# Attention stage unrolled, weighted values in three bursts a group, small work moved from VectorE to ScalarE and GpSimd

### What does this kernel compute?

```python
h = einsum('bhid,oi,od->bho', x, weighted_sum, weight)      # 512 image tokens
h = concatenate([h, txt], axis=1)                           # 640 tokens
xn = layernorm(h)
# causal attention, 16 heads of 16
Q, K, V = split(xn @ Wq.T + bq), split(xn @ Wk.T + bk), split(xn @ Wv.T + bv)
weights = softmax(where(causal, Q @ K.T / 4, -inf))
h = h + merge(weights @ V) @ Wo.T + bo
h = h + moe_attention(layernorm(h))                         # 16 experts; not touched here
```

### Which lines change?

The attention loop is written out. The weighted values are split at query 320 instead of 512, and come in three bursts a group instead of six. VectorE keeps the first step of the cut (the minimum of the two maxima of the last tile) and the division. The four other steps of the cut, the low half and the residual add go to GpSimd, which reads them from SBUF; ScalarE makes the copies out of PSUM that this takes (`at_full`, `added`). GpSimd's additions to values and h are spread over the heads.

```diff
-        PV = {(0, 1): (0, (0,)), (1, 0): (0, (1,)), (1, 1): (0, (2, 3)),
-              (2, 1): (1, (0, 1)), (3, 0): (1, (2, 3)), (3, 1): (1, (4,))}
+        PV = {(0, 1): (0, (0, 1, 2)), (1, 1): (1, (0, 1)), (3, 0): (1, (2, 3, 4))}
...
-            step(1, 1, True, True, True)
-            with eng.Fori(1, B // 2 - 1) as i:
-                step(2 * i, 0, True, True, True)
-                step(2 * i + 1, 1, True, True, True)
-            step(B - 2, 0, True, True, True)
+            for b in range(1, B - 1):
+                step(b, b % 2, True, True, True)
...
+            def low_half(n):
+                pool.wait_ge(at_high, 2 * n + 2)
+                nc.gpsimd.tensor_tensor(at_lo[:], at_full[:], at_hi[:].bitcast(F32), ALU.subtract).then_inc(at_low, 1)
+            def attended(n, s, t):
+                pool.wait_ge(proj_out, n + 1)
+                pool.wait_ge(h_ready, n + 1)
+                nc.gpsimd.tensor_tensor(h[:, s, t], h[:, s, t], added[:, n % 2], ALU.add).then_inc(h2_done, 1)
+            def cut(m, g):
+                src = neg_max[:, (g + 1) % 2, :, 0:NT]
+                pool.wait_ge(piece_done, CUTS * m + 1)
+                if m:
+                    pool.wait_ge(max_turned, m)
+                nc.gpsimd.tensor_copy(max_piece[:, 0], src).then_inc(piece_done, 1)
+                pool.wait_ge(piece_done, CUTS * m + 2)
+                nc.gpsimd.tensor_tensor(max_rest[:], src, max_piece[:, 0], ALU.subtract).then_inc(piece_done, 1)
+                pool.wait_ge(piece_done, CUTS * m + 3)
+                nc.gpsimd.tensor_copy(max_piece[:, 1], max_rest[:]).then_inc(piece_done, 1)
+                pool.wait_ge(piece_done, CUTS * m + 4)
+                nc.gpsimd.tensor_tensor(max_piece[:, 2], max_rest[:], max_piece[:, 1], ALU.subtract).then_inc(piece_done, 1)
...
             def step(b, s, cur, nxt, prev):      # GpSimd
+                for r in range(HEADS):
+                    g, j = divmod(r, GH)
+                    if j == 0 and has_turn(g, cur, nxt):
+                        cut(4 * b + g + 3, g)
+                    if j == 0 and has_pv(g, cur, prev):
+                        if g:
+                            mask(b, g - 1)
+                        else:
+                            mask(b - 1, GROUPS - 1)
+                    if prev and 1 <= r <= 3:
+                        for t in (r - 1,) if r < 3 else (2, 3, 4):
+                            residual(b - 1, 1 - s, t)
+                    if prev and r in TAIL:
+                        part, t = TAIL[r]
+                        n = NT * (b - 1) + t
+                        if part == 0:
+                            low_half(n)
+                        else:
+                            attended(n, 1 - s, t)
+                    if nxt and r in VALUES_AT:
+                        values(b + 1, 1 - s, VALUES_AT[r])
...
-                    if j == 2 and has_pv(g, cur, prev):
+                    if j == 1 and has_pv(g, cur, prev):      # ScalarE
                         ot_copy(b, s, g, 0)
...
                         nc.scalar.copy(at_hi[:].rearrange("p c t -> p (c t)"), tail_bank[:, 0:C]).then_inc(at_high, 1)
+                        nc.scalar.copy(at_full[:].rearrange("p c t -> p (c t)"), tail_bank[:, 0:C]).then_inc(at_high, 1)
+                    if prev and r in TAIL and TAIL[r][0] == 1:
+                        n = NT * (b - 1) + TAIL[r][1]
+                        act.wait_ge(proj_done, n + 1)
+                        if n >= 2:
+                            act.wait_ge(h2_done, n - 1)
+                        nc.scalar.copy(added[:, n % 2], tail_bank[:, 0:C]).then_inc(proj_out, 1)
...
-                    if chunk == 0 or kt == NT - 1:
+                    if chunk == 0 or kt >= 3:
                         pe.wait_ge(ex_masked, NT * group + kt + 1)
-                    q0, q1 = ((kt * P, BANK), (BANK, T))[chunk]
-                    last_kt = (NT - 2, NT - 1)[chunk]
+                    q0, q1 = max(kt * P, chunk * HALF), (chunk + 1) * HALF
+                    last_kt = (2, NT - 1)[chunk]
```

More of the change, by code:

```diff
@@ L468, in attention_phase @@
         attn = sb("b_attn", [P, C])
+        at_full = sb("b_at_full", [P, NC, P])
         at_hi = sb("b_at_hi", [P, NC, P], F32R)
         at_lo = sb("b_at_lo", [P, NC, P], F32R)
+        added = sb("b_added", [P, 2, C])
         wo = ot[:, 0, 0, 0:NC * C].rearrange("p (c o) -> p c o", c=NC)
@@ L512, in attention_phase @@
         at_low = sem("b_at_low")
+        proj_out = sem("b_proj_out")
         proj_done = sem("b_proj_done")
@@ L527, in attention_phase @@
             TAIL[6 + 2 * t] = (1, t)
+        VALUES_AT = {6 + 2 * t: t for t in range(NT)}
         def iterate(eng, step):
@@ L632, in mask @@
                                             pattern=[[0, GH], [1, P]], channel_multiplier=-1).then_inc(ex_masked, 1)
[L634 to L649, removed]
-            def step(b, s, cur, nxt, prev):
[L652 to L658, removed]
+            def values(b, s, t):
+                if t == 0:
+                    if b >= 2:
+                        pool.wait_ge(pv_done, 8 * b - 8)
+                    pool.wait_ge(v_loaded, 16 * b + 16)
+                last = nc.gpsimd.tensor_tensor(v_pad[:, s, t, :, 0:DK], v_in[:, t].rearrange("p (h d) -> p h d", h=HEADS),
+                                               bias_v[:].rearrange("p (h d) -> p h d", h=HEADS), ALU.add)
+                if t == NT - 1:
+                    last.then_inc(v_ready, 1)
@@ new lines, in residual @@
+            def residual(b, s, t):
+                if t == 0:
+                    pool.wait_ge(h_loaded[s], 8 * (b - s) + 16)
+                nc.gpsimd.tensor_tensor(h[:, s, t], h[:, s, t], bias_o[:], ALU.add).then_inc(h_ready, 1)
+            def low_half(n):
[5 more added lines that the diff above has]
+                nc.gpsimd.tensor_tensor(h[:, s, t], h[:, s, t], added[:, n % 2], ALU.add).then_inc(h2_done, 1)
@@ L666, in ot_copy @@
                 group, sg = 4 * b + g - 1, (s if g else 1 - s)
-                cols = (slice(0, BANK), slice(BANK, T))[part]
+                cols = slice(part * HALF, (part + 1) * HALF)
                 act.wait_ge(pv_done, 2 * group + part + 1)
@@ L672, in ot_copy @@
                     act.wait_ge(o_turned, NT * (b - 1))
-                nc.scalar.copy(ot[:, sg, (g - 1) % GROUPS, cols], pv_bank[:, 0:cols.stop - cols.start]).then_inc(ot_out, 1)
+                nc.scalar.copy(ot[:, sg, (g - 1) % GROUPS, cols], pv_bank[:, 0:HALF]).then_inc(ot_out, 1)
             def exponentials(b, r, unit):
@@ L696, in step @@
                         act.wait_ge(at_turned, n + 1)
+                        if n:
+                            act.wait_ge(at_low, n)
                         nc.scalar.copy(at_hi[:].rearrange("p c t -> p (c t)"), tail_bank[:, 0:C]).then_inc(at_high, 1)
+                        nc.scalar.copy(at_full[:].rearrange("p c t -> p (c t)"), tail_bank[:, 0:C]).then_inc(at_high, 1)
[5 more added lines that the diff above has]
+                        nc.scalar.copy(added[:, n % 2], tail_bank[:, 0:C]).then_inc(proj_out, 1)
                     if cur:
@@ L706, in _ @@
             nc.vector.tensor_copy(consts_bf[:], consts[:]).then_inc(prep, 1)
-            dve.wait_ge(filled, 1)
             def row_maxima(b, r, unit):
@@ L711, in row_maxima @@
                 dve.wait_ge(mx_done, HEADS * UNITS * b + UNITS * r + unit + 1)
+                if j == 0 and unit == 0 and (HEADS * b + r) // GH >= 2:
+                    dve.wait_ge(piece_done, CUTS * ((HEADS * b + r) // GH - 1))
                 for _, k0, k1, col, to in ROW_UNITS[unit]:
@@ L715, in row_maxima, with cut @@
                 last.then_inc(mx_read, 1)
-            def cut(m, g, n):
+            def cut(m, g):
                 src = neg_max[:, (g + 1) % 2, :, 0:NT]
[L720 to L736, removed]
+                dve.wait_ge(mx_read, GH * UNITS * (m + 1))
+                nc.vector.tensor_tensor(src[:, :, NT - 1:NT], src[:, :, NT - 1:NT], neg_max[:, (g + 1) % 2, :, NT:NT + 1],
+                                        ALU.min).then_inc(piece_done, 1)
             def step(b, s, cur, nxt, prev):
@@ L748, in step @@
                         nc.vector.reciprocal(rden[:], turned[:, :, DK]).then_inc(rden_done, 1)
-                    if turn and j < 2:
-                        cut(m, g, 4 * j)
+                    if turn and j == 0:
+                        cut(m, g)
                     if part == 0:
@@ L757, in step @@
                         row_maxima(b + 1, r, 0)
-                    if turn and j == 0:
-                        cut(m, g, 1)
                     if nxt:
                         row_maxima(b + 1, r, 1)
[L762 to L769, removed]
                     if nxt:
                         row_maxima(b + 1, r, 2)
[L772 to L778, removed]
                     if turn and j == 1:
@@ L849, in weighted_values @@
                     col += E0[unit]
-                    if chunk == 0 or kt == NT - 1:
```

(9 more changed lines are left out.)

### What does the profiler show before the change?

The page is one execution under the profiler, slowest core; times in us unless marked ns, Lnnn a source line. Parts: engine busy times, 40 slices in busy tenths (PEclk is TensorE's granted clock), DMA queues, the critical chain, the costliest instruction groups (busy, mean ns, idle before and its releaser), DMA issues.

```text
span 3768.3 us, 66141 instructions
## 1 busy us (share of the span) xinstructions
PE 3524.8 (94%) x24532; PEld 2939.1 (78%) x24532; DVE 2879.0 (76%) x6401; ACT 975.3 (26%) x1442; POOL 731.7 (19%) x908
## 2 busy tenths in 40 slices
PE   6888849999999999689999999999999999999997
PEld 6888824555555555379999999999999999999995
DVE  7677668888888888266777877788778777777875
ACT  2444405555555555411001101100110110011001
POOL 2434432323232323220000000000000000000000
PEclk9999959999999999789999999999999999999998
DMA  5555353344334342130000000000000000000000
GB/s 189 188 199 197 142 151 83 98 98 97 99 94 102 94 102 70 40 94 1 22 8 15 22 22 8 15 22 8 22 15 22 8 15 22 8 22 15 15 1 21
DMA packets 99448, 232.02 MB, mean 62 GB/s; under 512 B 13329, under 2 KB 53905, under 8 KB 99153
## 3 DMA queue, kind: packets, MB, share of 16 engines
q1 hardware_dynamic: 99152, 228.00, 20.7%
HBM read 153.59 MB, written 74.38 MB: 60 GB/s over the span
## 4 chain that ended last, share of the span: by engine, by line
PE 53%; DVE 3%; issue 1%; DMA 1%; ACT 0%; POOL 0%; POOLq 0%; DVEq 0%; SPq 0%
PE c_q_ps L1455 11%; PE c_q_ps L1457 11%; PE c_q_ps L1456 11%; PE c_y_ps L1506 4%; PE c_y_ps L1507 3%; PE c_y_ps L1508 3%; PE c_y_ps L1490 2%; PE c_y_ps L1485 1%; DVE c_h_res L1429 1%; PE c_x_ps L1475 1%; PE c_x_ps L1476 1%; PE c_x_ps L1477 1%; PE c_x_ps L1528 1%; PE c_x_ps L1527 1%; PE c_x_ps L1517 1%
## 5 line engine op out<-in xcount | busy, mean ns | idle before, releaser
L1455 PE MATMUL c_q_ps<-c_p_hi,c_xt_hi 128*128 128x384 f32 x2560 | 891.1, 348 | 18.7 <-DVE c_qkv_odd L1279 7.9
L1457 PE MATMUL c_q_ps<-c_p_hi,c_xt_lo 128*128 128x384 f32 x2560 | 871.0, 340 | 0.0
L1456 PE MATMUL c_q_ps<-c_p_lo,c_xt_hi 128*128 128x384 f32 x2560 | 868.0, 339 | 0.0
L713 DVE TENSOR_REDUCE b_neg_max<-b_mx_ps 128x1 f32<-128x512 f32 (+3 forms) x1536 | 684.8, 483 | 113.0 <-PE b_mx_ps L814 78.5
L680 ACT ACTIVATE b_ex<-b_st_ps 128x1024 f32<-128x1024 f32 (+1 forms) x512 | 496.6, 971 | 453.6 <-PE b_st_ps L834 443.0
L1455 PEld LDWEIGHTS c_q_ps<-c_p_hi,c_xt_hi 128*128 128x128 f32 x2560 | 486.5, 190 | 57.2 <-DVE c_p_lo L1259 17.2
L811 PE MATMUL b_mx_ps<-b_ks,b_qs 96*128 96x512 bf16 (+3 forms) x1536 | 427.7, 317 | 87.5 <-DVE b_consts_bf L706 29.8
L1456 PEld LDWEIGHTS c_q_ps<-c_p_lo,c_xt_hi 128*128 128x128 f32 x2560 | 486.9, 190 | 25.2
L1457 PEld LDWEIGHTS c_q_ps<-c_p_hi,c_xt_lo 128*128 128x128 f32 x2560 | 486.2, 190 | 0.0
L1279 DVE SCALAR_TENSOR_TENSOR c_qkv_odd<-c_q_ps,c_w,c_qkv_odd 128x384 f32<-128x384 f32 x560 | 345.2, 616 | 103.2 <-PE c_q_ps L1457 88.1
L1279 DVE SCALAR_TENSOR_TENSOR c_qkv<-c_q_ps,c_w,c_qkv 128x384 f32<-128x384 f32 x560 | 345.2, 617 | 98.3 <-PE c_q_ps L1457 95.2
(11 more groups left out here) (181 smaller groups left out, 5571.3 us busy)
## 6 DMA issues: line engine op xcount, KB each, us to landing
a_x_in<-x_t SPq DMA_DIRECT2D x16, 2048.0 KB, 9.7
s_pieces<-a_pieces SPq DMA_DIRECT2D x16, 1920.0 KB, 7.5
b_qs<-s_pieces SPq DMA_DIRECT2D x64, 240.0 KB
b_ks<-s_pieces SPq DMA_DIRECT2D x64, 240.0 KB
s_h<-a_h SPq DMA_DIRECT2D x16, 640.0 KB, 10.6
s_v<-a_v_out SPq DMA_DIRECT2D x16, 640.0 KB, 3.4
b_qs<-s_pieces SPq DMA_DIRECT2D x64, 160.0 KB
b_ks<-s_pieces SPq DMA_DIRECT2D x64, 160.0 KB
```

The lines of the kernel that those rows point to most:

```text
L713: last = nc.vector.tensor_reduce(neg_max[:, g % 2, j, to:to + 1], mx_bank[:, unit % 2, col:col + k1 - k0], AX.X, ALU.max, negate=True)
L1455: nc.tensor.matmul(dst, xt_hi[:, s, c, rows], p_hi[:, c, e], start=(c == 0), stop=False)
L1456: nc.tensor.matmul(dst, xt_hi[:, s, c, rows], p_lo[:, c, e], start=False, stop=False)
L1457: last = nc.tensor.matmul(dst, xt_lo[:, s, c, rows], p_hi[:, c, e], start=False, stop=(c == NC - 1))
```

### How long did it take before?

| what | value |
|---|---|
| time, median of 3 runs (lowest, highest) | 3768.61 us (3763.6, 3768.83) |
| profiled execution, its own time | 3770.07 us |
| its span | 3768.3 us |
| TensorE busy, whole span | 3524.8 us (94%) |
| VectorE, ScalarE, GpSimd busy | 2879.0, 975.3, 731.7 us |
| stretch 700 to 1000 us (attention): TensorE busy | 288.94 us |
| the same: VectorE, ScalarE, GpSimd busy | 254.75, 170.68, 94.03 us |
| stretch 700 to 1300: VectorE's low halves L776 and residual add L768 | 20.3 and 19.8 us |
| the same: VectorE's pieces of the maxima L730, L732, L734, L736 | 6.7, 17.7, 18.5, 8.4 us |

### Faster or slower?

The edit cost 0.69% of the run time.

The changed kernel takes 3793.8 us (median of 4 runs, 3792.95 to 3797.5) against 3768.72 us of the kernel before beside it: a ratio of 1.0069, 95% interval 1.0055 to 1.0083. It is slower by 0.7%. The profiled execution has a span of 3795.8 us.

What follows compares the result with a forecast made beforehand. TensorE was taken to set the attention stage's pace, VectorE close behind. 3768 - 24 (loop) - 40 (bursts) - 30 (VectorE waits) + 64 (masks) + 12 (projection) gave about 3750, lowered to 3740 us; range 3670 to 3795.

Steps and rivals of the forecast that it cites:

- Three bursts fewer in a group save 31 to 48 us: Attention stage, TensorE's weighted values: three fewer bursts in each of 64 groups, each saving 0.16 to 0.25 us.
- The projection waits for two copies and GpSimd, 12 us: Projection: waits for two ScalarE copies and a GpSimd subtraction, two waits of 0.5 us a batch, perhaps 12 us lost.
- A third of the 90 us in which TensorE waits for VectorE comes back, 30 us: Attention stage: TensorE waits about 90 us for VectorE's row maxima; moving work off VectorE wins 30 us of it.
- TensorE's stalls hide a part of its waits for VectorE, so 10 us less than the sum: Attention stage: TensorE's stalls partly hide its remaining waits for VectorE, so the forecast goes from about 3750 to 3740 us.
- Cuts ahead of the masks cost 1 us a group, 64 us: GpSimd: four small operations on the maxima delay the same group's masks, stalling 1 us a group, 64 us in all.
- The loop, about 24 us: Attention loop: writing it out saves TensorE's matmul wait for issue, 3.9 us a turn over six turns, about 24 us.
- The way to a slower kernel: VectorE's minimum comes late, cuts take longer, every first burst stands nearly 2 us, 120 us in all; slower had chance 0.22.

### Why was the prediction wrong?

The prediction was 3740 us, faster; the kernel took 3793.8 us against 3768.72 (ratio 1.0069). The main cause is two losses that the sum did not hold, together larger than the gain of the loop. GpSimd's wait for the load of the next values, for which the sum had no term, cost 26 us by the medians and 32 by the ratios: with that load issued at the start of the step and nothing else altered, the changed kernel took 3767.54 us, ratio 0.9985. Gathering the weighted values into three long bursts, which the sum had as a gain of 40 us, cost 29 us: the written-out loop alone took 3741.42 us, with three bursts added 3770.18 us. Writing out the loop gained 30 to 33 us (ratio 0.9913). The rest of the change, the work moved off VectorE with GpSimd's new order, was worth nothing that shows in the time: 3770.18 us without it and 3767.54 with it, values early. By the ratios: -0.87% for the loop, +0.78% for the bursts, -0.06% for the moved work, +0.84% for the wait.

These shares hold for this order of the steps. With six bursts kept, the moved work made the kernel 10 us slower (3751.94 us against 3741.42, with overlapping intervals), and on top of the moved work the three bursts cost 15.6 us and not 29. In the profiled executions, the attention stage alone became 26 us shorter by the loop, 33 longer by the bursts, 8 shorter by the moved work and 31 longer by the wait.

- **Three bursts fewer in a group save 31 to 48 us.** This step failed, and turned into a loss of 29 us. The count of TensorE's time was sound: the bursts of a group took 3.66 us instead of 4.08. But the prediction took TensorE for a server that always has work. In the heads without a burst it goes at the pace of VectorE's row maxima, with two banks between them, and the short bursts had filled these pauses. A burst of 1.33 us outlasts the banks: VectorE stood up to 0.95 us behind one, in all 21 us more in 600 than without the long bursts, and TensorE's matmuls then waited for VectorE 27.3 us in 600 instead of 7.8. With the maxima over half of their columns, three bursts cost nothing (3727.33 us against 3724.97 with six), and an undisturbed step was 0.66 us shorter with them instead of 2.14 us longer. With only the small work taken off VectorE it was 1.04 us longer.
- **The projection waits for two copies and GpSimd, 12 us.** With the values early, no wait of TensorE for the low half is left in the list, so no such cost shows. What the prediction had not seen is in the same place, and is the second step that failed: it followed the new waits of the projection, but not what stands ahead of the low half in GpSimd's program. GpSimd runs its program in order, and the change put an addition that needs a DMA ahead of the low half. In the wait shown by the trace the load was issued 7 us before GpSimd came to that addition (714.04 and 721.04), and the addition could start 12.4 us after the issue. The added length of the groups with this wait sums to 28 us over 15 steps, near the 26 to 32 us that the early load gave back. The Trainium skill ("PSUM — Partial Sum Buffer", section "Engine vs sequencer instructions") calls the queues of ScalarE, VectorE and GpSimd strictly first in, first out; the trace agrees, where the low half started 0.68 us behind the waiting addition although its input had been ready 1.3 us before that addition began.
- **A third of the 90 us in which TensorE waits for VectorE comes back, 30 us.** Too large, and it hangs on the bursts. With six bursts and the values early, VectorE's busy time fell from 529.88 to 457.46 us in 600, TensorE's weight loads still waited for it 51.4 us instead of 60.4, and the step went from 60.43 to 60.68 us. With three bursts the same work moved made the step 0.85 us shorter, 14 us over 16 steps, of which the times show 3. Halving the reductions themselves, with six bursts, shortened the step by 2.27 us (60.43 to 58.16). The row that the prediction read, 53.6 us in 600, is of the weight loads; the row of the matmuls themselves has 5.9 us, and their ends are modelled. Neither row is the time that comes back: with the reductions halved, the weight loads' wait fell from 60.4 to 26.3 us in 600 and the matmuls' from 7.8 to nothing listed, and about 23 us came back. The Trainium skill ("TensorE: Matmul & The Clock Gate", section "Architectural detail: the array is 16× 32×32, not 1× 128×128") says that TensorE's queue can pull weight loads ahead of matmuls in flight. The trace agrees in so far as the two overlap: with the loop alone the matmuls were busy for 590.37 us of 600 and the weight loads for 338.41. That this is why the two rows differ by a factor of nine is not shown.
- **TensorE's stalls hide a part of its waits for VectorE, so 10 us less than the sum.** The opposite happened. In the changed kernel VectorE waited for row scores 131.2 us in 600 instead of 66.7, and TensorE's matmuls waited for VectorE 23.2 us instead of 5.9.
- **Cuts ahead of the masks cost 1 us a group, 64 us.** The mechanism exists, the term was too large. The four cuts took 1.03 us from the first to GpSimd's first instruction for the masks (710.43 to 711.46). TensorE's matmuls and weight loads of the bursts waited 4.0 and 14.0 us in 600 for the masks, so at most 18 us, or 30 us in a stage of 1,000.
- **The loop, about 24 us.** Right, by two small errors that partly cancel. The prediction took the matmul's own idle time, 3.9 us, for each of six turns. The trace has five groups with a turn, each 4.9 to 6.2 us longer than one without, since the instructions behind the turn were late too: 28 us together. Without the loop the attention stage became 26 us shorter, and the time 30 to 33 us. On branches the Trainium skill ("Runtime: NRT & Kernel Launch", section "Instruction fetch mechanics") says that a taken branch out of the window of loaded instructions must wait for their fetch. The trace agrees in so far as TensorE's first weight load behind one turn waited 3.83 us for issue alone.
- **The way to a slower kernel** that the prediction named was the masks, with every first burst standing nearly 2 us, to end near 3805 us. The kernel did become slower, by other ways, and that 3793.8 us lies close to that figure is chance. There was luck in the sum too: for the moved work it had 64 + 12 - 30 = 46 us of loss where 3 us of gain were measured, which hid a part of the other errors.

### What carries over to other kernels?

Before short pieces of matmul work are merged, see what runs in the gaps between them: where TensorE feeds another engine through two banks, a piece longer than that engine can bridge with them can cost more than the starts it saves. Before work is put on an engine that has time, follow its whole program in order: any instruction that may wait for a DMA holds up all behind it, and a load that was early enough for its old place may be late for the new one. Do not read a wait of one engine for another as the time that comes back when the other has less to do; lighten the other engine in a run, and see by how much a step gets shorter. And measure changes together as well as alone: here the same moved work lengthened the step a little with short bursts and shortened it with long ones.

### What was not expected of the hardware?

- A turn of the loop on five engines lengthened its group by 4.9 to 6.2 us. In the turn at 809 us, with a group 5.8 us longer, the wait of the first weight load for issue was only 3.83 us of it; a second wait for issue, 1.59 us, came 5.6 us later in the same turn.
- The load of 640 KB of values has a median of 12.3 us from issue to landing behind the loads of a group's scores, and 6.1 us when issued ahead of them. The tiles of the changed kernel and of the one with the early load:

```profile
DMA to landing us min/median/max: 3.9/12.3/17.1
```

```profile
DMA to landing us min/median/max: 4.0/6.1/17.3
```

- The 128x20 casts and subtractions took 0.20 to 0.23 us in the mean on GpSimd. On VectorE the same four took 0.18 to 0.49 us in the mean among the tail's work and 0.17 us in the first steps, without it; why they took longer there is not shown.
